# Four layers of graph attention: first score tiles from the parts of q and k, masks and last block in halves, a new order of steps

### What is the reference?

```python
# layer 0: one head           e = leaky_relu(s1 + s2.T, 0.1); softmax(mask(e)) @ hidden; elu
# layer 1: eight heads of 32
scores = einsum('bhnd,bhmd->bhnm', q, k) / sqrt(dk)
attn = softmax(where(adj, scores, -inf)); out = relu(attn @ v) @ Wo
# layer 2: eight heads        e = leaky_relu(s_i + s_j, 0.2); softmax(mask(e)) @ h; elu
# layer 3: as layer 1 without Wo, and a gate:
c = attn @ v
gate = sigmoid(concat([c, x]) @ Wg.T + bg)
return gate * x + (1.0 - gate) * c
h = maximum(layernorm(x), 0); x = x + layer(h, adj, ...)     # four times
```

### Which lines change?

The first two score tiles (head 0, query tiles 0 and 1) of v=2 and of v=6 are no longer read from the stack; three products over 32 partitions, straight from the parts, add up in the same bank. Loads of adjacency and passes of the mask are in halves. The row sums s_i and s_j of layer 2 come from weights laid out with 104 columns in place of 40, negated for s_i and repeated, so that one reduction and one subtraction on 40 partitions replace two each. In the last block of v=7, normalization, turning back and use of the context are in halves of the nodes (nh, ch), the last quarter of pv has a bank of its own, and the last gate is made, used and stored tile by tile. The whole order, the movers and the shifts are other ones.

```diff
-stats:0 w0:0 ht:0.0 ht:0.1 s2:0 v0:0.0 v0:0.1 norm:0 stats:1 ht:1.0 ht:1.1 v0:0.2 lk:0.0 mask:0 v0:1.0 norm:1 v0:1.1
...
-sc:2.0 sc:2.1 sc:2.2 sc:2.3 stats:3 tr:2.0 qk:2.1.0 sc:2.4 sc:2.5 tr:2.1 tr:2.2 sc:2.6 sc:2.7 tr:2.3 sc:2.8 qk:2.1.1
...
-tr:7.28 tr:7.29 rb:7.1 cn:7.0 pv:7.2 tr:7.30 pv:7.3 tr:7.31 no:7.1 ga:7.1 cn:7.1 gate:7.0 gate:7.1
+w0:0 ht:0.0 stats:0 ht:0.1 stats:1 v0:0.0 norm:0 mask:0.0 s2:0 norm:1 v0:0.1 e:0.0 mask:0.1 e:0.1 ht:1.0 ht:1.1
...
+vp:2.0 elu:1.1 sc:2.0 sc:2.1 wa:0 elu2:1.1 vp:2.1 sc:2.2 tr:2.0 sc:2.3 tr:2.1 sc:2.4 sc:2.5 stats:3 qk:2.1.0 sc:2.6
...
+sc:7.31 tr:7.26 ri:7.1 ga:7.0 tr:7.27 tr:7.28 tr:7.29 lk:1.3 rb:7.1 pv:7.2 cn:7.0 tr:7.30 tr:7.31 nh:7.0 pv:7.3
+ch:7.0 gate:7.0 nh:7.1 ga:7.1 ch:7.1 gate:7.1
...
+STRAIGHT = ((2, 0), (2, 1), (6, 0), (6, 1))
...
             def load_adj(g):
-                sp.dma_start(adj[g].rearrange("p (t n) -> p t n", t=NT),
-                             adj_in[g, :, :].rearrange("(t p) n -> p t n", p=P)).then_inc(adj_loaded[g], 16)
+                for j in range(2):
+                    sp.dma_start(adj[g].rearrange("p (t n) -> p t n", t=NT)[:, 2 * j:2 * j + 2, :],
+                                 adj_in[g, 2 * P * j:2 * P * (j + 1), :].rearrange("(t p) n -> p t n", p=P))\
+                        .then_inc(adj_loaded[g][j], 16)
...
+                if step == LAST:
+                    for k in range(2):
+                        t = 2 * step[2] + k
+                        sp.wait_ge(S["tile_ready"], portion("tile_ready", step, k, 2))
+                        sp.dma_start(out[g, P * t:P * t + P, :], hn[g][:, t, :]).then_inc(out_stored, 16)
+                    return
...
                 if kind == "ad":
...
-                        for o, first in ((1, h), (0, 32 + h)):
-                            ins = vec.tensor_copy(flat[rows_h, first:first + 45:44], a_cols[rows_h, :, o])
+                        for first in (h, 64 + h, 96 + h):
+                            vec.tensor_copy(flat[rows_h, first:first + 109:108], a_cols[rows_h, :, 1])
+                        ins = vec.tensor_scalar(flat[rows_h, 32 + h:141 + h:108], a_cols[rows_h, :, 0], -1.0, None,
+                                                op0=ALU.mult)
...
                 if kind == "mask":
-                    dve.wait_ge(adj_loaded[g], 16)
-                    vec.tensor_scalar(mask[g][:, :, :].rearrange("p t n -> p (t n)"), adj[g], 0.0, MASKED,
-                                      op0=ALU.is_equal, op1=ALU.mult).then_inc(S["mask_ready"], 1)
+                    j = step[2]
+                    dve.wait_ge(adj_loaded[g][j], 16)
+                    half = slice(2 * N * j, 2 * N * (j + 1))
+                    vec.tensor_scalar(mask[g][:, :, :].rearrange("p t n -> p (t n)")[:, half], adj[g][:, half], 0.0,
+                                      MASKED, op0=ALU.is_equal, op1=ALU.mult).then_inc(S["mask_ready"], 1)
...
                 if kind == "rows":
-                    vec.tensor_reduce(top[0:8, 12:13], bank[0:8, :], axis=AX_X, op=ALU.max)
-                    vec.tensor_reduce(top[32:40, 12:13], bank[0:8, :], axis=AX_X, op=ALU.max).then_inc(link_dve, 1)
+                    vec.tensor_reduce(top[0:40, 12:13], bank[64:104, :], axis=AX_X, op=ALU.max).then_inc(link_dve, 1)
                     dve.wait_ge(link_dve, w.next_link())
-                    vec.tensor_scalar(rows[g][0:8, :], bank[0:8, :], top[0:8, 12:13], None,
-                                      op0=ALU.subtract).then_inc(link_dve, 1)
-                    dve.wait_ge(link_dve, w.next_link())
-                    vec.tensor_scalar(rows[g][32:40, :], bank[32:40, :], top[32:40, 12:13], None,
-                                      op0=ALU.add).then_inc(S["rows_ready"], 1)
+                    vec.tensor_scalar(rows[g][0:40, :], bank[0:40, :], top[0:40, 12:13], None,
+                                      op0=ALU.subtract).then_inc(S["rows_ready"], 1)
...
+                if kind == "nh":
+                    half = step[2]
+                    dve.wait_ge(S["out_made"], done("out_made", ("pv", v, 2 + half)))
+                    dve.wait_ge(S["rb_ready"], done("rb_ready", ("rb", v, 1)))
+                    dve.wait_ge(S["gate_made"], done("gate_made", before(step, "gate")))
+                    src = pscore[turn(("pv", v, 3), SCORE_BANKS) % 3] if half == 1 else pout
+                    cols_h = slice(2 * P * half, 2 * P * (half + 1))
+                    vec.tensor_tensor(ot[:, 1, cols_h], src[:, cols_h], rb[:, cols_h], ALU.mult)\
+                        .then_inc(S["oth_ready"], 1)
...
                 if kind == "gate":
...
+                    for k in range(2 if step == LAST else 1):
+                        if step == LAST:
+                            dve.wait_ge(S["tile_tanh"], portion("tile_tanh", step, k, 2))
+                            half, th, ready = slice(2 * j + k, 2 * j + k + 1), tanh[g][j][:, k:k + 1, :], "tile_ready"
...
                 if kind == "sc":
                     b, t, head = unpack(step[2])
-                    if t == 0:
+                    if straight(step):
+                        pe.wait_ge(S["hi_ready"], done("hi_ready", ("qk", v, b, 1)))
+                        pe.wait_ge(S["lo_ready"], done("lo_ready", ("qk", v, b, 1)))
+                        bank = score_bank(step)
+                        rows_h = slice(32 * head, 32 * head + 32)
+                        for k, (part_q, part_k) in enumerate(((0, 2), (0, 3), (1, 2))):
+                            last = mm(bank[:, :], split[rows_h, part_q, P * t:P * t + P], split[rows_h, part_k, :],
+                                      start=k == 0, stop=k == 2)
+                        last.then_inc(S["scores_made"], 1)
+                        return
+                    if first_of_stack(step):
                         pe.wait_ge(stacked[b][head], stacks(v, b))
...
+                if kind == "ch":
+                    half = step[2]
+                    pe.wait_ge(S["oth_ready"], done("oth_ready", ("nh", v, half)))
+                    for t in range(2 * half, 2 * half + 2):
+                        last = nc.tensor.transpose(bank[:, P * t:P * t + P], ot[:, 1, P * t:P * t + P], ident[:, :])
+                    last.then_inc(S["ch_made"], 1)
```

More of the change, by code:

```diff
@@ L76 @@
[L76 to L85, removed]
@@ L91 @@
[L91 to L95, removed]
@@ L96 @@
-tr:7.15 sc:7.21 sc:7.22 tr:7.16 tr:7.17 sc:7.23 sc:7.24 sc:7.25 tr:7.18 tr:7.19 gate:6.1 tr:7.20 tr:7.21 sc:7.26
-sc:7.27 pv:7.1 sc:7.28 tr:7.22 tr:7.23 no:7.0 tr:7.24 tr:7.25 sc:7.29 sc:7.30 sc:7.31 tr:7.26 tr:7.27 ga:7.0 ri:7.1
-tr:7.28 tr:7.29 rb:7.1 cn:7.0 pv:7.2 tr:7.30 pv:7.3 tr:7.31 no:7.1 ga:7.1 cn:7.1 gate:7.0 gate:7.1
+w0:0 ht:0.0 stats:0 ht:0.1 stats:1 v0:0.0 norm:0 mask:0.0 s2:0 norm:1 v0:0.1 e:0.0 mask:0.1 e:0.1 ht:1.0 ht:1.1
+lk:0.0 mask:1.0 v0:0.2 s2:1 tr:0.0 v0:0.3 e:0.2 e:0.3 v0:1.0 tr:0.1 e:1.0 pv0:0.0 v0:1.1 lk:1.0 pv0:0.1 e:1.1
@@ new lines @@
+elu:0.0 tr:0.2 v0:1.2 tr:0.3 mask:1.1 elu2:0.0 pv0:0.2 pv0:0.3 e:1.2 v0:1.3 elu:0.1 tr:1.0 elu2:0.1 stats:2 tr:1.1
+pv0:1.0 tr:1.2 pv0:1.1 pv0:1.2 ht:2.0 e:1.3 ht:2.1 qk:2.0.0 norm:2 qk:2.0.1 elu:1.0 tr:1.3 ad:0 pv0:1.3 elu2:1.0
+vp:2.0 elu:1.1 sc:2.0 sc:2.1 wa:0 elu2:1.1 vp:2.1 sc:2.2 tr:2.0 sc:2.3 tr:2.1 sc:2.4 sc:2.5 stats:3 qk:2.1.0 sc:2.6
+tr:2.2 tr:2.3 sc:2.7 sc:2.8 qk:2.1.1 tr:2.4 tr:2.5 sc:2.9 sc:2.10 tr:2.6 tr:2.7 sc:2.11 maskt:0.0 tr:2.8 sc:2.12
+pv:2.0 sc:2.13 sc:2.14 tr:2.9 norm:3 tr:2.10 tr:2.11 sc:2.15 sc:2.16 sc:2.17 tr:2.12 lk:0.1 ht:3.0 ht:3.1 tr:2.13
@@ new lines @@
+tr:2.14 sc:2.18 sc:2.19 sc:2.20 tr:2.15 qk:3.0.0 tr:2.16 sc:2.21 ri:2.0 sc:2.22 tr:2.17 sc:2.23 tr:2.18 qk:3.0.1
+tr:2.19 sc:2.24 sc:2.25 pv:2.1 sc:2.26 tr:2.20 tr:2.21 sc:2.27 tr:2.22 tr:2.23 bias:0 rb:2.0 sc:2.28 tr:2.24 sc:2.29
+tr:2.25 no:2.0 sc:2.30 sc:2.31 tr:2.26 pv:2.2 ri:2.1 sc:3.0 tr:2.27 tr:2.28 tr:2.29 sc:3.1 sc:3.2 tr:2.30 rb:2.1
+tr:2.31 sc:3.3 pv:2.3 sc:3.4 tr:3.0 sc:3.5 no:2.1 sc:3.6 tr:3.1 tr:3.2 sc:3.7 y:2.0 y:2.1 tr:3.3 qk:3.1.0 stats:4
+tr:3.4 sc:3.8 qk:3.1.1 tr:3.5 norm:4 tr:3.6 sc:3.9 sc:3.10 ht:4.0 sc:3.11 ht:4.1 tr:3.7 rows:4 vp:4.0 cols:4 sc:3.12
@@ new lines @@
+tr:3.26 elu2:4.1 rb:3.0 stats:6 maskt:1.1 no:3.0 sc:3.30 sc:3.31 tr:3.27 tr:3.28 pv:3.2 ri:3.1 norm:6 tr:3.29
+tr:3.30 ht:6.0 tr:3.31 ht:6.1 qk:6.0.0 qk:6.0.1 pv:3.3 rb:3.1 no:3.1 y:3.0 sc:6.0 sc:6.1 y:3.1 lk:0.3 stats:5 sc:6.2
+tr:6.0 sc:6.3 vp:6.0 tr:6.1 norm:5 sc:6.4 tr:6.2 sc:6.5 ht:5.0 ht:5.1 sc:6.6 sc:6.7 rows:5 sc:6.8 vp:5.0 cols:5
+sc:6.9 tr:6.3 sc:6.10 vp:5.1 sc:6.11 tr:6.4 sc:6.12 xp:5 tr:6.5 tr:6.6 vp:6.1 lk:1.1 tr:6.7 xa:5.0 xa:5.1 xa:5.2
+xb:5.0 xa:5.3 xb:5.1 xb:5.2 sc:6.13 pv:6.0 tr:6.8 xb:5.3 qk:6.1.0 qk:6.1.1 sc:6.14 sc:6.15 tr:6.9 tr:6.10 bc:5.0
@@ new lines @@
+bc:5.1 ms:5.0 ms:5.1 ms:5.2 ms:5.3 bc:5.2 pc:5.0 bc:5.3 sc:6.16 pc:5.1 tr:6.11 bc:5.4 pc:5.2 bc:5.5 tr:6.12 pc:5.3
+tr:6.13 bc:5.6 pc:5.4 sc:6.17 bc:5.7 pc:5.5 sc:6.18 pc:5.6 tr:6.14 sc:6.19 sc:6.20 ri:6.0 tr:6.15 sc:6.21 pc:5.7
```

(101 more changed lines are left out.)

30 lines of the change are left out of this document (13 added, 17 removed), and 32 rows, old and new, of the table DELAY.

### Where does the old version spend its time?

The page is one execution under the profiler, slowest core; times in us unless marked ns, Lnnn a source line. Parts: engine busy times, 40 slices in busy tenths (PEclk is TensorE's granted clock), DMA queues, the critical chain, the costliest instruction groups (busy, mean ns, idle before and its releaser), DMA issues.

```text
span 317.5 us, 7548 instructions; the slowest of 8 cores (316.6 to 317.5 us)
## 1 busy us (share of the span) xinstructions
PE 295.1 (93%) x2700; PEld 226.7 (71%) x2700; DVE 250.6 (79%) x626; ACT 226.3 (71%) x535; POOL 61.0 (19%) x112
## 2 busy tenths in 40 slices
PE   7999787999999999899979898999996999999993
PEld 7778556577777587799755677589865657878772
DVE  2699846999987977999994589888989658965735
ACT  1378343999997689946886298974898779897721
POOL 2200100320000115447610013516841000000000
PEclk9999999999999999999999999999999999999999
DMA  6990007163440271000000800053000261700001
GB/s 149 276 316 23 0 3 160 40 133 67 100 100 4 62 146 59 2 2 6 3 0 2 185 13 1 2 116 87 4 0 3 52 148 32 169 33 3 33 2 66
DMA packets 14890, 20.68 MB, mean 65 GB/s; under 512 B 2307, under 2 KB 7686, under 8 KB 14854
## 3 DMA queue, kind: packets, MB, share of 16 engines
q1 hardware_dynamic: 14854, 20.20, 26.2%
HBM read 6.56 MB, written 1.05 MB: 24 GB/s over the span
## 4 chain that ended last, share of the span: by engine, by line
PE 63%; ACT 7%; DVE 3%; POOL 3%; issue 2%; SPq 1%; DMA 1%; POOLq 0%; ACTq 0%; DVEq 0%
PE ptrans L1096 14%; PE pscore L1089 8%; PE pmisc L1059 8%; PE pout L1123 8%; PE ptrans L1193 5%; PE pmisc L1051 4%; PE pmisc L1174 4%; ACT probs L699 3%; PE pmisc L1165 2%; PE pmisc L1137 2%; PE pscore L1165 2%; PE pscore L1182 2%; ACT probs_t L708 2%; SPq L491 1%; PE pmisc L1020 1%
## 5 line engine op out<-in xcount | busy, mean ns | idle before, releaser
L699 ACT ACTIVATE probs<-probs,shift 128x512 f32<-128x512 f32 x128 | 91.5, 718 | 9.8 <-DVE shift L835 9.6
L835 DVE CUSTOM_DVE_ANT_0 probs<-pscore,mask 128x512 f32<-128x512 f32 x128 | 84.0, 686 | 16.0 <-issue 11.4
L1096 PE MATMUL ptrans<-ident,probs 128*128 128x128 f32 x544 | 78.4, 275 | 7.2 <-ACT probs_t L708 4.7
L1096 PEld LDWEIGHTS ptrans<-ident,probs 128*128 128x128 f32 x544 | 63.1, 140 | 26.9 <-issue 10.4
L708 ACT ACTIVATE probs_t<-ptrans 128x512 f32<-128x512 f32 x94 | 54.3, 594 | 11.0 <-PE ptrans L1096 10.0
L1089 PE MATMUL pscore<-stack 96*128 96x512 f32 x128 | 52.8, 465 | 1.3 <-DMA stack<-split 0.7
L533 POOL TENSOR_TENSOR rstd<-vare,power 128x4 f32<-128x4 f32 x8 | 8.1, 1014 | 126.6 <-DVE vare L780 126.6
L1123 PE MATMUL pout<-probs_t,val 128*32 128x256 f32 x512 | 30.7, 382 | 0.0
L905 DVE SCALAR_TENSOR_TENSOR edges<-pscore,steep_sj,edge_t 128x512 bf16<-128x512 f32 x40 | 27.0, 743 | 1.5 <-PE pscore L1182 1.0
L1089 PEld LDWEIGHTS pscore<-stack 96*128 96x128 f32 x128 | 22.2, 190 | 6.5 <-issue 2.8
L1193 PE MATMUL ptrans<-part,edges 128*128 128x66 bf16 x768 | 25.7, 193 | 0.4 <-ACT part L665 0.4
(11 more groups left out here) (139 smaller groups left out, 484.3 us busy)
## 6 DMA issues: line engine op xcount, KB each, us to landing
stack<-split SPq DMA_DIRECT2D x96, 128.0 KB, 2.4
probs_t<-in_adj SPq DMA_DIRECT2D x2, 1024.0 KB, 12.9
x<-in_x SPq DMA_DIRECT2D x4, 256.0 KB, 5.2
result<-hn SPq DMA_DIRECT2D x4, 256.0 KB, 2.2
w_v<-in_wv SPq DMA_DIRECT2D x2, 256.0 KB, 8.6
w_qk<-in_wg SPq DMA_DIRECT2D x1, 512.0 KB, 4.6
ot<-in_w0t SPq DMA_DIRECT2D x1, 256.0 KB, 3.9
w_s<-in_w SPq DMA_DIRECT2D x1, 256.0 KB, 6.4
```

The source lines that it names most:

```text
L699: sc.activation(buf[:, :], buf[:, :], ACT.Exp, scale=-1.0, bias=shift[g][:, step[2]:step[2] + 1], accum_out=sums[g][:, b, t, head:head + 1 ...
L835: vec.tensor_tensor_reduce(out=probs[turn(step, SCORES) % RING][:, :], in0=pscore[turn(step, SCORE_BANKS) % 3][:, :], in1=mask[g][:, t, :] ...
L1096: last = nc.tensor.transpose(dst[:, P * c:P * c + P], src[:, P * c:P * c + P], ident[:, :])
```

### What were the times without the change?

| what | value |
| --- | --- |
| time, median of 3 (range) | 318.73 us (318.59 to 319.55) |
| the profiled execution: its own time, its span | 319.26 us, 317.5 us |
| spans of the eight cores | 316.6 to 317.5 us |
| TensorE busy | 295.1 us (93%) |
| VectorE busy | 250.6 us (79%) |
| ScalarE busy | 226.3 us (71%) |
| chain that ended last: TensorE, ScalarE, VectorE | 63%, 7%, 3% |
| copies into stacks | 96 of 128 KB, median 2.4 us to landing |

### What was predicted before the run?

TensorE was taken to hold most of the chain of waits, with idle time to fill. Terms -1.5 + 1.0 - 0.8 - 0.4 - 1.0 - 1.0 gave -3.7 us, 3.2 kept for overlap: 315.5 us, range 312.6 to 318.4.

### Did it help?

The kernel now needs 0.63% less time.

The changed kernel takes 317.11 us (median of 4 runs, 316.86 to 317.69) where the kernel before, in the same comparison, takes 319.10 us (4 runs). The ratio is 0.9937, with a 95% interval of 0.9925 to 0.9948: faster by 0.63%, about 2.0 us. The forecast was 315.5 us. In some executions of every kernel the cores of one die or of both have a lower granted clock and the time is 4 to 9% longer; the ratios leave these out.

What follows compares the result with a forecast made beforehand.

Steps and rivals of the forecast that it cites:

- What bounds the kernel: Whole kernel: TensorE holds most of the chain of waits, but not everywhere; the change acts mostly where it is not full.
- Straight tiles in layer 1: Before layer 1's first scores: two tiles start some 4 to 5 us earlier, their passes filling idle time; about 1.5 us gained.
- Their price: Two more products a tile: 1.4 us inside TensorE's idle time before layer 1's scores; in layer 3, 1.0 of 1.4 us lost.
- Mask in halves: At the start: half the adjacency mask can begin earlier and releases the first tile after about 0.6 us; 0.8 us gained.
- One reduction and one subtraction for the rows of layer 2: The one pass of the rows shortens two chains; 0.4 us gained together, less the longer filling of the diagonal.
- The ending in halves: At the end: the first gate product runs ahead and the last passes are of half the size; 1.0 us gained.
- The new order: Outside the other stretches: may fill gaps of TensorE; 1.0 us gained, the weakest term, resting on no row.
- The way to the other side: Gains before layer 1 swallowed by VectorE and ScalarE, 2.7 us of extra products lengthen TensorE's chain; near 320.2 us; slower 0.09.

### Why was the prediction right in its range and wrong in its parts?

The change is a gain of 0.63% because the new order, with the shorter chain for layer 2's rows that it needs, fills TensorE's idle time, and because the straight score tiles (three products over 32 partitions in place of one over 96) give more than half of that back. With all score tiles read from the stacks again and nothing else changed, the kernel took 314.75 us (0.9842 of the kernel before, against 0.9937): the straight tiles cost about 3.0 us. The other side is read from the traces, from the low part of the first q of layer 1 to the end of the span, by the median of the eight cores. There the kernel before takes 271.2 us and the changed one 269.5; the new order with the code of before takes 268.8, which is 2.4 us less than before. Undoing the single pass of the rows in the changed kernel costs 1.5 us there, undoing the ending in halves 0.6, and reading all tiles from the stacks wins 2.65. These four add up to the 1.8 us measured. In layer 0, ahead of that mark, the slowest core gains another 0.5 us.

Point by point:

- **What bounds the kernel.** The prediction said that TensorE carries the chain and has idle time to be filled. That was right. Its waits fell from some 17 to some 13 us.
- **Straight tiles in layer 1, gain of 1.5 us: wrong, the step that failed.** It was argued that the first score product stood at 54.40 us because the stacks were being copied from 48.08 on, so that straight products could start 4 to 5 us earlier. The row of that product had no wait for a stack, on any core. TensorE was busy with the last products of layer 0 and all of v until then. In the changed kernel the first score starts at 53.61 us, 5.88 us behind the start of the pass that makes k's low part; read from the stacks it starts 5.73 us behind it. The gain is zero.
- **Their price: the size was right in total, its place wrong.** 2.7 us of extra products were estimated, 1.4 of them hidden in TensorE's idle time before the first scores and 1.0 counted as lost. The traces show 1.04 us in layer 1 and 1.01 us in layer 3, and 0.3 us more in each at the start of the straight products and behind them; all of it is exposed, and the whole kernel loses 3.0 us. The idle time of that stretch was not open to straight tiles. In the changed kernel TensorE idles 1.62 us up to 49.12; the parts are ready at 48.42, which leaves 0.7 us of it, and the order puts the tiles 5 us later. The profile puts that wait down to the pass that makes the low part. The product that ends it reads vx, which VectorE copies only behind that pass, from 48.34 to 49.02. The Trainium skill, in "TensorE: Matmul & The Clock Gate", section "LDWEIGHTS (loading the stationary operand)", says that a weight load of 32 rows takes as long as one of 128, since columns count; the trace agrees with 183 ns (median) for the loads of 32 rows and 190 ns for those of 96.
- **Mask in halves, 0.8 us, because a half begins earlier and releases the first tile: another mechanism.** Whole masks in the new order cost 2.3 us (319.85 us, ratio 1.0008). What counts is not that the first tile is released sooner. The mask now stands ahead of the second graph's normalization, and with a whole transfer TensorE waits 2.40 us there on the slowest core; on five of the eight cores the clock falls as well. In the kernel before the mask stood behind that normalization, so the 2.3 us are a loss of the new order that the halves avoid, and no gain over the kernel before. Order and halves together bring the end of layer 0 forward by 0.9 us (median of the cores) or 0.5 us (latest core).
- **One reduction and one subtraction for the rows of layer 2 in place of two each, 0.4 us: too small.** With two each the kernel loses 1.1 us by its ratio (318.47 us, 0.9970) and 1.5 us by the traces from layer 1 on. In the kernel before TensorE had no wait there; the new order made the chain tight, and the shorter pass keeps it off TensorE.
- **The ending in halves, 1.0 us: 0.6 to 0.7 us measured** (whole: 318.34 us, ratio 0.9958, and 0.6 us in the traces). TensorE's own work fills the ending until 310.88 us, and halves do not shorten that. The gain is in the stretch up to VectorE's last pass (11.32 in place of 11.48 us) and behind it, at the smaller last store (2.2 in place of 2.6 us).
- **The new order, 1.0 us, called the weakest term: too small.** From layer 1 on it is worth 2.4 us with the code of before (1.4 to 2.7 us on the single cores) and 1.9 us with the new code. Over the whole kernel, with the code of before, it is worth only 0.21% (319.28 us, 0.9958 to 1.0001), because on the slowest core TensorE waits 2.3 us in layer 0 behind the whole mask and most of the gain is lost. The whole new code with the order of before took 322.19 us (1.0081). That is 4.6 us more than with the new order, but in that kernel VectorE's mask had also moved ahead of the second normalization, which cost it time in layer 0, so the 4.6 us are not the order's alone.
- **The way to the other side.** The prediction named as its strongest rival that the extra products of both layers, 2.7 us, lengthen TensorE's chain. That price is what was measured (2.65 us in the traces); what outweighed it was the order and the rows. Its sum is off by a little: 318.7 + 2.7 - 1.0 is 320.4 us, and not 320.2.

So the sum of -3.7 us, taken as -3.2, came out at -2.0 by terms that erred both ways: the straight tiles +3.0 instead of -0.5, and the order, the rows and the ending together 4.5 us instead of 2.4. That these errors cancelled was luck; the main mechanism of the prediction, an earlier first score, did not occur. What is not settled is which moves in the order count: order, movers and shifts were only run together. Nor is it settled what the halves of the mask would be worth in the order of before.

### What carries over to other kernels?

Before a transfer is bypassed, look at what the instruction behind it waited for. A product that starts after a long copy has been issued may still be waiting only for its own engine, and then the bypass is pure cost. Price a split product by its number of instructions and columns, not by its rows. And judge an order together with the small changes that let it stand: run leaving each one out, and look at all cores, since one core that loses its clock sets the time. When an order is put back for an experiment, compare each engine's order in the trace: one step more in a table can let two others change places. Last, split the time at a mark that every kernel has; behind it, single parts of 0.6 us could be told apart here.

### What did the runs show of the hardware?

- Products of 512 columns in this reduced 32-bit format took 0.26 us each over 32 partitions and 0.27 to 0.29 us over 96, from the start of the first to the start of what follows, for six and for two in a row. Two tiles as six products cost 1.3 us more than as two, 0.3 of it at the start of the straight products and behind them.
- Passes of VectorE over 8 and over 40 partitions took the same: 0.68 and 0.69 us for the reduction, 0.74 us for the subtraction of 512 elements.
- With the mask whole in the new order, TensorE waited 0.8 to 2.4 us for the second normalization. Five cores, with waits of 1.1, 1.5, 1.6, 2.2 and 2.4 us, were then granted a clock of 0.65 to 0.92 over windows of 4 us between 16 and 24 us; three, with 0.8, 0.8 and 1.3 us, kept 1.00. With the code of before in the new order one core kept 1.00 after a wait of 1.8 us. So the length of that one wait does not tell alone. Two cores of one execution whose normalizations started 0.2 us apart differed in it, 0.80 and 0.77 against 1.00.
- The same start varies between cores and executions by the landing of the second graph's x: the end of the passes that read it (the statistics) came at 11.4 to 13.0 us on the eight cores of the changed kernel, and the low part of the first q of layer 1 ranged from 43.9 to 46.0 us, earliest and latest on the same two cores. That is as much as the whole measured gain, and only the slowest core's counts.
